# Block-diagonal keys written by ScalarE, and score matmuls over 32-channel row tiles

### Which function is being tuned?

```python
def _self_attn(h, w_qkv, b_qkv, w_so, b_so):      # windows of 64 tokens, rolled by 32
    ...
    scores = jnp.einsum('bnqhd,bnkhd->bnhqk', q, k) / jnp.sqrt(jnp.float32(D)).astype(h.dtype)
    attn = jax.nn.softmax(scores, axis=-1)
    o = jnp.einsum('bnhqk,bnkhd->bnqhd', attn, v).reshape(B, L, C)
    o = jnp.roll(o, SHIFT, axis=1)
    return o @ w_so + b_so

def _topk_cross_attn(h, ctx, w_q, b_q, w_kv, b_kv, w_co, b_co):
    ...
    scores = jnp.einsum('bqhd,bkhd->bhqk', q, k) / jnp.sqrt(jnp.float32(D)).astype(h.dtype)
    top_s, top_i = jax.lax.top_k(scores, TOPK)     # 16 of 120 keys
    attn = jax.nn.softmax(top_s, axis=-1)
    ...

h = _ln(x) * (1 + sc_msa) + sh_msa
h = _self_attn(h, w_qkv, b_qkv, w_so, b_so)
x = x + h * g_msa
h = _ln(x) * (1 + sc_mca) + sh_mca
h = _topk_cross_attn(h, context, w_q, b_q, w_kv, b_kv, w_co, b_co)
x = x + h * g_mca
h = _ln(x) * (1 + sc_mlp) + sh_mlp
h = _swiglu(h, w_m1, b_m1, w_m2, b_m2)
x = x + h * g_mlp
```

### What was edited?

ScalarE writes each key tile directly, in four activations from PSUM. Each takes all 128 channels times a 0/1 column `hm[:, j]` (1 in the channels of head j of every group of four heads), with a bias masked alike. So `kbd1` and `kbdc` have four column blocks, not sixteen, and a matmul for group g contracts the 32 channels (one row tile of the array) of that group. The 256 spreading DMAs and the zeroing of the two tiles go. A window-score tile now holds one group of four heads for both items of the pair, in place of eight heads of one item. The order on TensorE and ScalarE is changed: three score matmuls of different row tiles follow each other, and the window queries are copied right behind the window keys.

```diff
-            def spread(dst, src, moved):
-
-                for h in range(NH):
-                    sp.dma_start(dst[D * h:D * h + D, :, h, :], src[D * h:D * h + D, :, :]).then_inc(moved, 16)
-
-            def window_keys(w):
-                sp.wait_ge(k1T_ok, after(w, 1))
-                sp.wait_ge(pe_S1, after(w - 1, 4))
-                spread(kbd1, k1T, kbd1_in)
-
-            def cross_keys(w):
-                sp.wait_ge(kcT_ok, after(w, 1))
-                sp.wait_ge(pe_Sc, after(w - 1, 8))
-                spread(kbdc, kcT, kbdc_in)
...
+            dve.wait_ge(id_ok, 1)
+            v.tensor_reduce(hm[:, :], ident[:, :].rearrange("p (g j d) -> p j g d", j=4, d=D), AX.XY, ALU.add) \
+                .then_inc(hm_ok, 1)
...
-                v.memset(kbd1[:, :, :, :], 0.0).then_inc(zero_ok, 1)
-
+
+                dve.wait_ge(su_dve, 3)
+                dve.wait_ge(hm_ok, 1)
+                v.tensor_scalar(kb1[:, :], hm[:, :], col("b_qkv", 1), None, ALU.mult).then_inc(hm_ok, 1)
+                v.tensor_scalar(kbc[:, :], hm[:, :], col("b_kv", 0), None, ALU.mult).then_inc(hm_ok, 1)
...
             def window_keys(w):
                 act.wait_ge(pe_qk1, after(w, 1))
-                act.wait_ge(kbd1_in, after(w - 1, 16 * NH))
-                a.activation(k1T[:, :, :], two(bank(1, C, TP, 2 * TP)), ACT.Identity, bias=col("b_qkv", 1)) \
-                    .then_inc(k1T_ok, 1)
+                act.wait_ge(pe_S1, after(w - 1, 4))
+                for j in range(4):
+                    a.activation(kbd1[:, :, j, :], two(bank(1, C, TP, 2 * TP)), ACT.Identity, scale=hm[:, j:j + 1],
+                                 bias=kb1[:, j:j + 1]).then_inc(k1T_ok, 1)
...
             def cross_keys(w):
                 act.wait_ge(pe_ckv, after(w, 1))
-                act.wait_ge(kbdc_in, after(w - 1, 16 * NH))
-                a.activation(kcT[:, :, :], two(bank(3, C, 0, 2 * LC)), ACT.Identity, bias=col("b_kv", 0)) \
-                    .then_inc(kcT_ok, 1)
+                act.wait_ge(pe_Sc, after(w - 1, 8))
+                for j in range(4):
+                    a.activation(kbdc[:, :, j, :], two(bank(3, C, 0, 2 * LC)), ACT.Identity, scale=hm[:, j:j + 1],
+                                 bias=kbc[:, j:j + 1]).then_inc(kcT_ok, 1)
...
                 if 3 in live:
                     pcT_copy(i3, 4)
                     pcT_copy(i3, 5)
+                    pcT_copy(i3, 6)
                 if 2 in live:
                     scores_copy(i2, 0)
-                if 3 in live:
-                    pcT_copy(i3, 6)
+                    scores_copy(i2, 1)
+                    scores_copy(i2, 2)
+                if 3 in live:
                     pcT_copy(i3, 7)
                 if 1 in live:
                     act.wait_ge(pe_z1, after(i1, 1))
                     act.wait_ge(pe_v1, after(i1 - 1, 1))
                     modulated(1, h1T_ok, h1T, 2, of_mix)
-                if 2 in live:
-                    scores_copy(i2, 1)
                 if 3 in live:
                     oc_copy(i3, 1)
-                if 2 in live:
-                    scores_copy(i2, 2)
                 if 1 in live:
                     window_keys(i1)
+                    window_queries(i1)
                 if 3 in live:
                     act.wait_ge(modb_ok, after(i3, 1))
                     act.wait_ge(pe_y2, after(i3, 1))
@@ -1137,17 +1120,14 @@
                     scores_copy(i2, 3)
                     exps(i2, 0, 0)
                     scores_copy(i2, 4)
-                if 1 in live:
-                    window_queries(i1)
-                if 2 in live:
                     scores_copy(i2, 5)
-                    scores_copy(i2, 6)
-                    exps(i2, 0, 1)
                 if 0 in live:
                     if live == range(1):
                         act.wait_ge(w_ln, 32)
                     nx_copy(i)
                 if 2 in live:
+                    scores_copy(i2, 6)
+                    exps(i2, 0, 1)
                     scores_copy(i2, 7)
...
             def window_scores(w, t):
                 pe.wait_ge(q1T_ok, after(w, 1))
-                pe.wait_ge(kbd1_in, after(w, 16 * NH))
-                b, q = t // 2, t % 2
-
+                pe.wait_ge(k1T_ok, after(w, 4))
                 if t == 0:
                     pe.wait_ge(vcA_ok, after(w, 1))
                 elif t == 1:
@@ -1310,23 +1288,23 @@
                     pe.wait_ge(v1_ok, after(w, 2))
                 elif t == 3:
                     pe.wait_ge(d1_ok, after(w, 4, 1))
-                for h in range(2):
-                    n = S1_BANK[t]
-                    r = mm(ps[64 * h:64 * h + 64, 512 * n:512 * n + 512], q1T[:, b, WIN * h:WIN * h + WIN],
-                           kbd1[:, b, 8 * q:8 * q + 8, WIN * h:WIN * h + WIN])
+                rows32 = slice(32 * t, 32 * t + 32)
+                for b in range(2):
+                    for h in range(2):
+                        o = 512 * S1_BANK[t] + TP * b
+                        r = mm(ps[64 * h:64 * h + 64, o:o + TP], q1T[rows32, b, WIN * h:WIN * h + WIN],
+                               kbd1[rows32, b, :, WIN * h:WIN * h + WIN])
                 r.then_inc(pe_S1, 1)
...
-                    pe.wait_ge(kbdc_in, after(w, 16 * NH))
+                    pe.wait_ge(kcT_ok, after(w, 4))
                     pe.wait_ge(qcT_ok, after(w, 1))
-                mm(bank(SC_BANK[t], L, 0, 4 * LC), qcT[:, b, :], kbdc[:, b, 4 * c:4 * c + 4, :]
+                mm(bank(SC_BANK[t], L, 0, 4 * LC), qcT[32 * c:32 * c + 32, b, :], kbdc[32 * c:32 * c + 32, b, :, :]
                    .rearrange("p h k -> p (h k)")).then_inc(pe_Sc, 1)
...
+                if 3 in live:
+                    probs_T(i3, 6)
                 if 2 in live:
                     cross_scores(i2, 0)
-                if 3 in live:
-                    probs_T(i3, 6)
-                if 2 in live:
                     cross_scores(i2, 1)
+                    cross_scores(i2, 2)
                 if 3 in live:
                     probs_T(i3, 7)
-                if 2 in live:
-                    cross_scores(i2, 2)
                 if 1 in live:
                     pe.wait_ge(t2_ok, after(i1, 2, 1))
                     turned(2, z1, z1_ok, i1).then_inc(pe_z1, 1)
@@ -1560,14 +1536,13 @@
                 if 2 in live:
                     cross_scores(i2, 3)
                     cross_scores(i2, 4)
+                    cross_scores(i2, 5)
                 if 3 in live:
                     turned(7, y2T, y2T_ok, i3).then_inc(pe_y2t, 1)
-                if 2 in live:
-                    cross_scores(i2, 5)
-                    cross_scores(i2, 6)
                 if 0 in live:
                     inputs_T(i)
                 if 2 in live:
+                    cross_scores(i2, 6)
                     cross_scores(i2, 7)
                 if 1 in live:
                     cross_kv(i1)
...
                     window_scores(i1, 1)
+                    window_scores(i1, 2)
                 if 3 in live:
                     pe.wait_ge(u_ok, after(i3, 4))
                     for c in range(HID // C):
                         r = mm(bank(7, C, 0, TP), wm2[:, c, :], u[:, c, :], c == 0, c == HID // C - 1)
                     r.then_inc(pe_y3, 1)
-                if 1 in live:
-                    window_scores(i1, 2)
```

More of the change, by code:

```diff
@@ L85, in pixart_layers_kernel @@
         bso = sb("bso", C, 1)
+        hm = sb("hm", C, 4)
+        kb1, kbc = sb("kb1", C, 4), sb("kbc", C, 4)
         x0 = sb("x0", L, 2, C)
@@ L95, in pixart_layers_kernel @@
         k0T = sb("k0T", C, 2, LC)
-        kcT = sb("kcT", C, 2, LC)
         v0 = sb("v0", LC, 2, C)
@@ L118, in pixart_layers_kernel @@
         q1T = sb("q1T", C, 2, L)
-        k1T = sb("k1T", C, 2, L)
-        kbd1 = sb("kbd1", C, 2, NH, L)
+        kbd1 = sb("kbd1", C, 2, 4, L)
         vbd1 = sb("vbd1", 128, 2 * 2 * NG, 2, 32)
-        m1 = sb("m1", L, 2, NH)
-        d1 = sb("d1", L, 2, NH, WIN)
+        m1 = sb("m1", L, NG, 8)
+        d1 = sb("d1", L, NG, 8, WIN)
         ones1 = sb("ones1", 128, 2, 32)
@@ L126, in pixart_layers_kernel @@
         x1w = sb("x1w", L, 2, C)
-        p1T = sb("p1T", 128, 2, NH // 2, L)
+        p1T = sb("p1T", 128, NG, 4, L)
         o1T = sb("o1T", C, 2, L)
@@ L134, in pixart_layers_kernel @@
         qcT = sb("qcT", C, 2, L)
-        kbdc = sb("kbdc", C, 2, NH, LC)
+        kbdc = sb("kbdc", C, 2, 4, LC)
         S = sb("S", L, 2, NH, LC)
@@ L188, in pixart_layers_kernel @@
         x4_out, = sems("x4_out")
-        kbd1_in, kbdc_in = sems("kbd1_in kbdc_in")
+        hm_ok, = sems("hm_ok")
         pe_z0, pe_q0, pe_v0, pe_S0, pe_P0T, pe_ev, pe_rl = sems("pe_z0 pe_q0 pe_v0 pe_S0 pe_P0T pe_ev pe_rl")
@@ L275, in pixart_layers_kernel @@
         N_MODS = NE * 2 + 2 + 12
-        N_ZERO = 8
+        N_ZERO = 6
         N_ROW_LOADS, N_SMALL, N_BIG = 13, 8, 5
@@ L384, in body @@
                     values_to_B(i2)
-                if 1 in live:
-                    window_keys(i1)
```

(36 more changed lines are left out.)

### What does the profiler show before the change?

The page is one execution under the profiler, slowest core; times in us unless marked ns, Lnnn a source line. Parts: engine busy times, 40 slices in busy tenths (PEclk is TensorE's granted clock), DMA queues, the critical chain, the costliest instruction groups (busy, mean ns, idle before and its releaser), DMA issues. The chain is left out here.

```text
span 540.2 us, 13328 instructions
## 1 busy us (share of the span) xinstructions
PE 426.4 (79%) x3497; PEld 297.5 (55%) x3497; DVE 408.9 (76%) x2038; ACT 342.4 (63%) x800; POOL 259.6 (48%) x428
## 2 busy tenths in 40 slices
PE   2685669759899978988998799889998984766346
PEld 2564527436756765666566656565667543534234
DVE  1323043899989998979898989798999899498900
ACT  0424526548778867967787778777887773566233
POOL 4500200425575566635754575457554563637432
PEclk9759679989999999989999999999999998698568
DMA  7200000101010101010101010101010001000000
GB/s 248 69 1 20 6 11 14 30 22 29 2 32 21 38 2 33 23 34 1 32 21 35 1 31 21 36 1 30 21 36 12 5 21 36 19 2 20 1 2 10
DMA packets 21417, 13.88 MB, mean 26 GB/s; under 512 B 6228, under 2 KB 20874, under 8 KB 21354
## 3 DMA queue, kind: packets, MB, share of 16 engines
q1 hardware_dynamic: 17650, 9.22, 6.6%
q10 hardware_dynamic: 3112, 1.97, 1.3%
q0 software_dynamic: 592, 2.03, 1.0%
HBM read 6.06 MB, written 1.05 MB: 13 GB/s over the span
## 5 line engine op out<-in xcount | busy, mean ns | idle before, releaser
L467 POOL TENSOR_TENSOR E_<-S,top 128x480 f32<-128x480 f32 x64 | 63.8, 1002 | 76.1 <-DVE top L624 75.8
L486 POOL TENSOR_TENSOR P<-E_,rc 128x480 f32<-128x480 f32 x64 | 66.8, 1059 | 20.4 <-DVE E_ L643 13.2
L624 DVE MAX8 top<-S 128x8 f32<-128x120 f32 x256 | 53.4, 270 | 16.2 <-ACT S L938 16.0
L636 DVE MATCH_REPLACE8 Sb<-top,S 128x120 f32<-128x120 f32 x256 | 65.5, 267 | 0.0
L628 DVE MATCH_REPLACE8 S<-top,S 128x120 f32<-128x120 f32 x256 | 65.5, 266 | 0.0
L1195 PE MATMUL ps<-kbdc,qcT 128*128 128x480 f32 x128 | 59.6, 575 | 0.7 <-ACT qcT L1040 0.7
L632 DVE MAX8 top<-S 128x8 f32<-128x120 f32 x256 | 53.0, 268 | 0.0
L1198 PE MATMUL ps<-ident,P 128*120 128x128 f32 x256 | 42.4, 299 | 11.7 <-POOL P L486 11.2
L1198 PEld LDWEIGHTS ps<-ident,P 128*120 128x120 f32 x256 | 32.4, 150 | 27.4 <-issue 16.0
L1195 PE MATMUL ps<-kbd,q1T 128*64 128x512 f32 x128 | 37.2, 685 | 11.7 <-issue 11.5
L430 POOL TENSOR_SCALAR ln<-mv 128x2 f32<-128x2 f32 x32 | 9.0, 281 | 74.3 <-issue 68.1
(11 more groups left out here) (206 smaller groups left out, 1048.3 us busy)
## 6 DMA issues: line engine op xcount, KB each, us to landing
kbd<-k1T SPq DMA_DIRECT2D x128, 8.0 KB
kbdc<-kcT SPq DMA_DIRECT2D x128, 7.5 KB
ew<-in_L_xcond_e_w ACTq DMA_DIRECT2D x1, 1152.0 KB
xM<-xA SPq DMA_DIRECT2D x8, 128.0 KB, 2.1
xB<-xM SPq DMA_DIRECT2D x8, 128.0 KB
c<-in_ctx SPq DMA_DIRECT2D x8, 120.0 KB, 2.2
vcM<-vcA SPq DMA_DIRECT2D x8, 120.0 KB, 2.9
vcB<-vcM SPq DMA_DIRECT2D x8, 120.0 KB, 2.5
```

The lines of the kernel that those rows point to most:

```text
L467: g.tensor_tensor(E_[:, h:h + 4, :], S[:, b, h:h + 4, :], top[:, b, h:h + 4, 0:1].to_broadcast([L, 4, LC]), ALU.subtract) \
L486: g.tensor_tensor(P[:, b, h:h + 4, :], E_[:, h:h + 4, :], rc[:, h:h + 4, None].to_broadcast([L, 4, LC]), ALU.mult).then_inc(P_ok, 1)
L624: v.max(top[:, b, h, 0:8], S[:, b, h, :]).then_inc(max1_ok, 1)
L636: v.match_replace(Sb[:, h, :], top[:, b, h, 8:16], S1[:, h % 4, :], GONE).then_inc(rep2_ok, 1)
```

### How long did it take before?

| | before |
|---|---|
| time, median of 3 runs | 542.05 us (540.58 to 543.01) |
| span of the profiled execution | 540.2 us |
| TensorE matmul, weight load | 426.4 us (79%), 297.5 us (55%) |
| VectorE | 408.9 us (76%) |
| ScalarE | 342.4 us (63%) |
| GpSimd | 259.6 us (48%) |
| one record of a cross-score matmul (`kbdc`), of a window-score matmul (`kbd`) | 566 ns, 593 ns (medians) |
| one ScalarE write of `k1T`, of `kcT` | 475 ns, 460 ns (means) |
| `kbd` and `kbdc` spreading DMAs | 128 of 8.0 KB, 128 of 7.5 KB |

### What was predicted before the run?

VectorE was taken to set the loop's pace, busy 54.98 us of 60. Losses of 6 x 1.2 + 6 x 0.8 = 12 us, less the fill's 6.5, made 5.5 us more: 547 us, range 535 to 554.

### Did it help?

The edit cost 3.0% of the run time.

The changed kernel takes 558.98 us (median of 4 runs, 556.07 to 563.08), the kernel before 542.53 us beside it: a ratio of 1.0295, 95% interval 1.024 to 1.0351. It is 16.4 us slower.

A forecast was written before the change was run, and what follows sets the result against it.

The forecast's parts named there:

- the fill's gain: Pipeline filling: VectorE's 8.19 us wait behind the window keys' sixteen DMAs shrinks; some 6.5 us go, once.
- the late first score: Each steady pass: first cross score stands behind transposes of probabilities 6, its copy behind pcT 6; about 1.2 us more.
- the price of the cross-key writes: Each steady pass: ScalarE's 1.4 us more ahead of the SwiGLU activations delays y3T; about 0.8 to 1 us more.
- the matmul time that the change may save buys little where VectorE is full: Loop: VectorE's work stays; saved matmul time (records of 0.57 and 0.59 us, perhaps three at a time) buys little.
- The longer window-key writes are hidden: Steady pass: the longer window-key writes delay y2T by 2 us, which the shifted VectorE just about hides.
- The strongest way out: Faster TensorE and removed DMAs make both losses vanish; the fill's gain and some drain stay: 534 us; faster had 0.3.

### Why was the prediction wrong?

The forecast was 547 us, slower than the kernel before; measured were 559.0 us against 542.5. The direction was right. Of the terms of the sum, the fill's gain and the late first score came out near their size, the price of the cross-key writes was too small, and the largest term was missing.

**The main cause: matmuls over 32 rows lower TensorE's granted clock, and for some microseconds TensorE's other work runs at half speed.** In the changed kernel the clock averages 0.855, before 0.918, and it falls to 0.50 once or twice in a pass of the loop. In the kernel before with 32-row contraction (and the window scores grouped as in the change), the time was 555.4 us against 543.2 and the clock 0.862: 12.1 us lost. With 128 rows put back into the changed kernel it took 551.6 us at clock 0.932: 7.4 us better, although its score matmuls ran one at a time again. Two more kernels tell the rows from idle time. Both issue every cross score twice, one both times over 32 rows, the other first over 128 and then over 32. With the same columns and the same TensorE busy time (182.4 and 182.7 us from 180 to 380 us) the first took 602.3 us at clock 0.844, the second 593.2 us at 0.922. That the rows can do it without idle time is therefore shown. The clock need not be the whole price of the rows: with the clock at 1.00, single 32-row scores between transposes came every 1.58 us where 128-row scores came every 1.24, and how much of the 12.1 us that makes was not measured. In the changed kernel TensorE was also idle more ahead of one of its two falls of the pass read (busy 3.46 us of the 6 from 264 us, before 6.00), and how much that adds was not measured.

The pieces add up in this way: kernel before 543.2; with the new order 549.2; with ScalarE's key writes (and the regrouped window scores) as well 551.6; with 32 rows as well 559.0. So 6.0 us, 2.4 us and 7.4 us. Taken in the other order they are 12.1 us for the 32 rows (555.4), -0.8 for the key writes (554.6) and 4.4 for the new order (559.0): the parts are not independent, and in both orders the rows are the largest.

**The step that failed: the matmul time that the change may save buys little where VectorE is full, and more the matmuls cannot do.** Its first half is right as far as it goes: VectorE's busy time is 409.8 against 408.9 us. But the prediction took the 32-row matmul to be the same matmul with less to do, so that its worst case was to gain nothing, and it put the effect on TensorE's other work at nothing without a reason. The measured effect is the 7.4 us above, 12.1 in the kernel before. The 32-row scores do run up to three at a time (three in 1.08 us), but the clock takes that back: TensorE's busy time stayed at 426.6 us though the cross and window scores in it shrank by 41.9 us. And TensorE, busy 53.64 us in 60 before, has little room for half speed. Where it reaches VectorE can be read in one pass. From VectorE's sum `x4` (behind the SwiGLU) to its router maximum the changed kernel takes 10.82 us, with a wait of 1.04 for TensorE's transposes, and 9.73 us with 128 rows put back. From the sum `x3` (behind the cross attention) to ScalarE's `h3T`, which starts the SwiGLU chain, it is 5.68 and 4.53 us, but of this 1.15 us only 0.39 is left when VectorE gets to `x4`. In both stretches TensorE's work in between runs partly at clock 0.50 in the one kernel and at 1.00 in the other.

**The fill gains 6.5 us: right.** VectorE's wait for the window scores went from 8.19 to 0.41 us. At the sum `x1` of the second pair, the kernel with new order and key writes at 128 rows stood at 89.47 us, the one with the new order alone at 96.35: 6.9 us.

**The first score behind the transposes of probabilities 6 costs 1.2 us a pass, 7.2 in all: right,** though the new order as a whole was measured and not this move by itself. In the kernel before with the new order alone VectorE's wait for the first scores went from 1.19 to 2.32 us, the loop pass from 55.1 to 56.1 us (means of three), and the kernel by 6.0 us.

**ScalarE's extra 1.4 us per pass for the cross keys costs 0.8 to 1 us: the path was right, the price too small.** The extra time of the writes came out as forecast. In the kernel with new order, key writes and 128 rows the four writes take 1.88 us in a row, where the one write before takes 0.46 us: 1.42 us more. The first row below is that kernel's, the second its `x4`, where VectorE now waits for the transposes of `y3T`, as forecast; it did not wait there in the kernel with the new order alone.

```profile
270.67 1.88 ACT L941 ACTIVATE kbdc<-ps,kbc,hm 128x240 f32<-128x240 f32 x4
...
283.54 0.42 DVE L733 TENSOR_TENSOR x<-ps,x 128x256 f32<-128x256 f32 x1 [0.68 <-PE ps L1178]
```

From `x3` to `x4` it is 18.10 us against 16.84 with the new order alone, 1.26 us more, and the loop pass went from 56.1 to 57.4 us. So nearly the whole delay of the writes reaches VectorE; the sum had taken the lower end, 0.8. Over the run, this part and the fill's gain together came out as 2.4 us of loss, where the forecast had 6 x 0.8 - 6.5, a gain of 1.7. The single write did become longer than the 0.47 us assumed: one with a scale and a bias column took 0.564 us (median) where `k1T` took 0.475. "ScalarE: Activation LUTs" of the Trainium skill (What ACT_TABLE_LOAD costs) gives about 93 ns for each such column operand; the rows show 89 ns. But writes in a row overlap, so four took 1.88 us and not four times 0.56, and this is not why the price was too small. In the kernels with 32 rows and the old order the same writes seem to cost nothing (554.6 against 555.4 us without them). That is a sum of two effects: the fill's gain is in it (8.8 us by the `x1` of the second pair, 92.22 against 100.98), and some 8 us are lost again behind it.

**The longer window-key writes are hidden: right.** From `x1` to `x3` VectorE takes 11.91 us with the key writes and 11.89 without, both in the new order at 128 rows.

**The range, 535 to 554, left no room for the missing term.** The strongest way out was sought on the faster side only. That the same edit might slow unrelated work on the same engine wasn't among the branches.

### What carries over to other kernels?

Before narrowing a matmul's contraction, look at what else TensorE does in the same microseconds and at the granted clock there: if the clock stands at full rate and the engine is nearly full, the time saved by overlapping row tiles can be paid back by all its neighbours. Test the narrowing by itself, with block zeros left in place; it takes a few lines and here showed 12 us that no count of instructions had. When an engine has hardly any idle time, a change of another engine's order can be priced by the one wait that it makes longer, times the passes: the estimate here was 7.2 us, and the new order alone cost 6.0. A saving that comes once, as in the fill, and a loss that comes in every pass hide each other in the total time; a mark in the middle of the trace (here a sum of VectorE) separates them.

### What did the runs show of the hardware?

- TensorE's granted clock is not held up by busy time alone. With each cross score issued twice and equal busy time (8.63 and 8.64 us of 10, then 10 of 10) the clock of the second ten microseconds was 0.54 where both were over 32 rows, and 1.00 where the first of each two had 128. From 180 to 380 us it was 0.90 and 0.98. Whether it is rows in use or something that goes with them, such as the data moved through the array, was not taken apart further.
- A single 32-row cross score is no shorter than a 128-row one: records of 0.561 against 0.566 us at least. The gain is only in the overlap of different row tiles: three in 1.08 us. Between transposes over 128 rows, single 32-row scores came every 1.58 us and 128-row scores every 1.24 us, both at clock 1.00.
- A ScalarE write of 128x256 with both scale and bias as columns took 0.564 us, with the bias alone 0.475 us. Four of the former in a row took 1.93 us.
